# Eight attention heads: where the neighbour sums, the projection and the mixing stand among the tiles' score products and transposes

### What does this kernel compute?

```python
def gat_layer(x, graph, W, b):
    h = x @ W
    s = jnp.einsum('bnd,bmd->bnm', h, h) * graph
    s = jnp.where(s == 0.0, NEG_INF, s)
    a = jax.nn.softmax(s, axis=2)
    return jnp.einsum('bnm,bmd->bnd', a, h) + b
heads = jax.vmap(lambda W, b: gat_layer(flow_x, graph, W, b))(Wh, bh)   # 8 heads, W 64 x 128
...
x = jax.nn.leaky_relu(cat, negative_slope=0.01)
out = gat_layer(x, graph, W_out, b_out)
return jax.nn.leaky_relu(out, negative_slope=0.01)
```

### Which lines change?

In `unit(h)` on TensorE, all that is not score or transposes is placed between a tile's score product and its transposes; before, it stood behind the transposes. The eight steps of the sums come as (0, 1), (2, 3, 4) and (5, 6, 7) at tiles 5, 7 and 1 of the following heads; before as (0, 1), (2), (3, 4), (5), (6), (7) at tiles 4, 5, 6, 7, 0 and 1. The last head takes (2) to (7) at its tile 7. `post` goes from tile 2 to tile 3; `mix` stays at tile 5. On ScalarE the exponential of a tile comes first at tiles 1, 5 and 7, `copy_sum` is at tile 1, and `copy_y` stands ahead of the copy of the transposed tile.

```diff
@@ TensorE, unit(h)
                 for i in range(NT):
                     score(h, i, xt, y[h // 2 % 2])
+                    if i == 1 and h >= 2:
+                        head_sum(h - 2, (5, 6, 7))
+                    if i == 3 and h >= 2:
+                        post(h - 2)
+                    if i == PROJECT_AT and h % 2 == 1 and h < LAST:
+                        pe.wait_ge(at.masked, 8 * h + i)
+                        project((h + 1) // 2, [at.ps_score[place[(h + 1) // 2, "pair"] % 2][:, c] for c in halves])
+                    if i == 5 and h >= 2:
+                        mix(h - 2)
+                    if i == 5 and h >= 1:
+                        head_sum(h - 1, (0, 1))
+                    if i == 7 and h >= 1:
+                        head_sum(h - 1, (2, 3, 4) if h < LAST else (2, 3, 4, 5, 6, 7))
                     if i >= LAG:
                         at.pe_turn(pe, h, i - LAG, ident)
                     elif h >= 1:
                         at.pe_turn(pe, h - 1, NT - LAG + i, ident)
-                    if h >= 2 and i < 2:
-                        head_sum(h - 2, (6 + i,))
-                    if h >= 2 and i == 2:
-                        post(h - 2)
-                    if i == PROJECT_AT and h % 2 == 1 and h < LAST:
-                        pe.wait_ge(at.masked, 8 * h + i)
-                        project((h + 1) // 2, [at.ps_score[place[(h + 1) // 2, "pair"] % 2][:, c] for c in halves])
-                    if h >= 2 and i == 5:
-                        mix(h - 2)
-                    if h >= 1 and i >= 4:
-                        head_sum(h - 1, ((0, 1), (2,), (3, 4), (5,) if h < LAST else (5, 6, 7))[i - 4])
@@ ScalarE, unit(h)
                 for i in range(NT):
-                    if i == 2 and h >= 2:
+                    exp_first = (h >= 2 and i in (1, 5)) or (h >= 1 and i == 7)
+                    if exp_first:
+                        at.act_exp(act, h, i)
+                    if i == 1 and h >= 2:
                         copy_sum(h - 2)
+                    if i == PROJECT_AT and h % 2 == 1 and h < LAST:
+                        pair = (h + 1) // 2
+                        copy_y(pair, at.ps_score[place[pair, "pair"] % 2][:, halves[0]])
                     if i >= LAG:
                         at.act_untie(act, h, i - LAG)
                     elif h >= 1:
@@
                     if i == 3 and h >= 2:
                         for q in range(2):
                             leaky(h - 2, q, banks[1 - q])
-                    at.act_exp(act, h, i)
-                    if i == PROJECT_AT and h % 2 == 1 and h < LAST:
-                        pair = (h + 1) // 2
-                        copy_y(pair, at.ps_score[place[pair, "pair"] % 2][:, halves[0]])
+                    if not exp_first:
+                        at.act_exp(act, h, i)
```

### Where does the old version spend its time?

The page is one execution under the profiler, slowest core; times in us unless marked ns, Lnnn a source line. Parts: engine busy times, 40 slices in busy tenths (PEclk is TensorE's granted clock), DMA queues, the critical chain, the costliest instruction groups (busy, mean ns, idle before and its releaser), DMA issues.

```text
span 449.2 us, 7856 instructions; the slowest of 8 cores (446.6 to 449.2 us)
## 1 busy us (share of the span) xinstructions
PE 390.7 (87%) x3058; PEld 195.1 (43%) x3058; DVE 312.5 (70%) x572; ACT 307.1 (68%) x474; POOL 164.2 (37%) x140
## 2 busy tenths in 40 slices
PE   7765999988985789999999999999998899689684
PEld 6653333333332244444444444444443356356453
DVE  4659788999947697667666676757521955785693
ACT  5557888998834596675767685858542856885783
POOL 3202797999932254443333342434310001000003
PEclk9956799999996999999999999999998999799988
DMA  6780000000000000000000000000000000000001
GB/s 146 226 143 5 1 1 0 0 1 0 1 2 1 0 1 1 1 1 1 2 1 1 0 2 1 1 0 1 1 2 0 2 1 0 1 1 1 1 2 23
DMA packets 9332, 6.56 MB, mean 15 GB/s; under 512 B 7120, under 2 KB 8272, under 8 KB 9296
## 3 DMA queue, kind: packets, MB, share of 16 engines
q1 hardware_dynamic: 9296, 6.07, 5.9%
HBM read 5.81 MB, written 0.26 MB: 14 GB/s over the span
## 4 chain that ended last, share of the span: by engine, by line
PE 43%; DVE 13%; ACT 7%; issue 5%; DVEq 0%; POOL 0%; ACTq 0%
PE bank L699 10%; PE bank L850 10%; DVE l_prob L644 5%; PE bank L672 5%; PE bank L711 3%; PE bank L1443 2%; DVE l_pt L691 2%; ACT l_prob L1604 2%; ACT l_prob L1610 2%; PE bank L882 2%; PE bank L1428 2%; PE bank L867 2%; ACT l_prob L651 1%; PE bank L843 1%; PE bank L1402 1%
## 5 line engine op out<-in xcount | busy, mean ns | idle before, releaser
L644 DVE CUSTOM_DVE_ANT_0 l_prob<-bank,mask 128x1024 f32<-128x1024 f32 x72 | 87.8, 1222 | 53.5 <-PE bank L850 52.8
L662 POOL TENSOR_SCALAR l_prob<-l_prob,l_rowinv 128x1024 f32<-128x1024 f32 x64 | 71.6, 1119 | 113.7 <-DVE l_rowinv L658 113.6
L651 ACT ACTIVATE l_prob<-l_prob,l_negmax 128x1024 f32<-128x1024 f32 x72 | 82.8, 1151 | 18.8 <-DVE l_negmax L644 18.8
L160 POOL TENSOR_TENSOR l_r<-l_r,l_ex 128x1024 f32<-128x1024 f32 x32 | 75.8, 2390 | 34.2 <-ACT l_ex L532 34.1
L850 PE MATMUL bank<-y,xt 64*128 64x512 f32 x256 | 71.0, 631 | 1.5 <-DVE y L988 1.0
L684 ACT ACTIVATE l_pt<-bank 128x512 f32<-128x512 f32 x72 | 43.0, 597 | 42.1 <-PE bank L672 41.5
L672 PEld LDWEIGHTS bank<-ident,l_prob 64*128 64x128 f32 x1152 | 46.5, 138 | 53.1 <-issue 45.4
L672 PE MATMUL bank<-ident,l_prob 64*128 64x64 f32 x1152 | 48.8, 224 | 9.3 <-DVE l_pt L691 8.7
L699 PE MATMUL bank<-l_pt,twin 128*64 128x512 f32 x224 | 56.6, 607 | 0.0
L691 DVE COPY l_pt<-bank 128x512 f32<-128x512 f32 x72 | 48.5, 673 | 7.8 <-PE bank L672 7.8
L476 DVE TENSOR_TENSOR l_u<-l_r,l_ps_d 128x1024 f32<-128x1024 f32 x32 | 39.0, 1218 | 12.1 <-PE l_ps_d L177 8.7
(11 more groups left out here) (286 smaller groups left out, 555.1 us busy)
## 6 DMA issues: line engine op xcount, KB each, us to landing
pairs<-in_adj_dram SPq DMA_DIRECT2D x4, 1024.0 KB, 12.9
l_ww<-in_L_gnn_Wh_dram SPq DMA_DIRECT2D x2, 256.0 KB, 18.4
x<-in_x_dram SPq DMA_DIRECT2D x1, 256.0 KB, 3.0
l_r<-in_L_gnn_H_dram SPq DMA_DIRECT2D x1, 256.0 KB, 3.4
l_wo<-in_L_gnn_W_out_dram SPq DMA_DIRECT2D x1, 256.0 KB, 16.9
out_dram<-x SPq DMA_DIRECT2D x1, 192.0 KB, 2.3
l_w_in<-in_L_gnn_W_dram SPq DMA_DIRECT2D x2, 32.0 KB, 2.6
l_fcw<-in_L_gnn_fcW_dram SPq DMA_DIRECT2D x2, 32.0 KB, 5.3
```

The costliest lines, as they stand in the source:

```text
L160: nc.gpsimd.tensor_tensor(r[s % 4][:], r[s % 4][:], ex[s % 2][:], ALU.add).then_inc(S["t_done"], 1)
L644: self.nc.vector.tensor_tensor_reduce(out=self.prob[i % 4][:], in0=score, in1=mask, scale=-1.0, scalar=3.0e38, op0=ALU.add, op1=ALU.min, a ...
L651: self.nc.scalar.activation(self.prob[i % 4][:], self.prob[i % 4][:], ACT.Exp, bias=self.negmax[:, c], scale=-1.0, accum_out=self.rowsum[: ...
L662: self.nc.gpsimd.tensor_scalar(self.prob[i % 4][:], self.prob[i % 4][:], self.rowinv[:, i % 4:i % 4 + 1], 1.0, ALU.mult, ALU.mult).then_in ...
```

### How fast was the old version?

| | |
|---|---|
| median of 3 executions | 452.38 us (451.96 to 479.75) |
| span of the profiled execution, slowest core | 449.2 us |
| span of the eight cores | 446.6 to 449.2 us |
| granted TensorE clock, mean of the cores of each die | 0.950 and 0.951 |
| busy share of the span: TensorE, VectorE, ScalarE, GpSimd | 87%, 70%, 68%, 37% |
| scores of the eight heads (L850) | first starts at 149.6 us, last at 322.7 us |

### What happened to the run time?

Change in run time: -1.7%.

The changed kernel takes 444.0 us in the median (443.4 to 445.6) against 452.45 us for the kernel before, measured beside it. The ratio is 0.9832, with a 95% interval of 0.9806 to 0.9858: about 7.6 us less, between 6.4 and 8.8. The ratio compares fast executions alone, without one of the kernel before that took 479.75 us; the two medians differ by 8.4 us. The profiled execution spans 441.6 us on its slowest core (before: 449.2).

The account below looks back on a forecast made before the run. TensorE was taken to set the time while the heads run. Gains of three times 1.5, two times about 1.2, 0.7 and 0.3 us made 7.9, less half a microsecond 7.4: 445.0 us, range 442.0 to 449.0.

Parts of the forecast that it names:

- TensorE as the limit: While the heads run, TensorE sets the time, busy for 18.99 and 19.82 of 20 us in two stretches.
- The price of an excursion, 0.35 us a group: Each TensorE trip to the sums and back costs 0.35 us; six become three in a middle head, 1.05 us less.
- The waits: TensorE's waits of 0.83 us for a copy and 0.18 before the post product; about 0.6 us left after.
- Plain heads at 1.5 us: Three heads without projection were each to become 1.5 us shorter, a middle one taking about 21.5 us.
- Projecting heads at 1.2: Two heads with projection were each to gain about 1.2 us, since the second copies collide there.
- Head 1 at 0.7 and the last head at +0.3: Head 1 was to gain 0.7 us by two excursions fewer, the last head about 0.3.
- The forecast wait among the last transposes: In the last head, six sums in one piece leave its last transposes waiting on each other's copies; gain about 0.3 us.
- The way to the other side: Groups of 2.7 us starve VectorE, each long group gives a microsecond of waits back, and the time is 455 us.
- the half microsecond taken off at the end: Half a microsecond deducted from the summed gain of 7.9 us for waits that the walk misses, leaving 7.4 us.

### Why was the prediction right in its number and partly wrong in its split?

**The main cause.** TensorE sets the time of the eight heads, and the change shortens each of the later ones: 23.03 to 21.73 us without projection, 23.96 to 22.84 with it, 7.7 us over the stage, as much as the measured difference (ratio 0.9832, that is 7.6 us). Two things do it: the post product and the sums now stand where TensorE would otherwise wait for VectorE's copy, and the sums come in three groups a head, not six. By the distances between starts, the 1.30 us of a plain head (one without projection) are about 1.0 us less waiting around the post product, 0.93 us from three excursions to the sums fewer (from scores and transposes to the sums and back), and 0.63 us given back behind the long groups. The first is the larger net part: with the post product alone put back behind the transposes of tile 2, a plain head took 22.40 us, so 0.67 us hang on its place, and the wait of 0.83 us before the transposes of tile 1 was back at 0.81. A head with projection lost only 0.16 us by it. Over the eight heads it was 3.0 us of the 7.7. The remaining 0.35 us of waiting was, in the trace of before, the delay of the post product behind the transposes of its tile (0.84 us from their start instead of 0.49). It is gone in the trace after and nearly so in that run (0.52 us); that it comes from ScalarE's earlier copy of the sums was read, not tried alone.

**TensorE as the limit: right.** It is busy for 19.85 of 20 us in both windows after.

**The price of an excursion, 0.35 us a group: right in size, wrong in what it brings.** The trace after has 0.35 to 0.39 us. But the prediction multiplied it by three groups fewer and called the result, 1.05 us, the core of a head's gain. With five groups in the new place and ScalarE's order fitted to them the kernel took 444.38 us, the same as with three, and a plain head 21.91 us: two excursions more cost 0.18 us, not 0.7 to 0.8. Behind a long group comes a tile without one, whose transposes meet the copy still under way (1.07 us from score to transposes instead of 0.86); neighbouring tiles with short groups don't have that. Net of this the three excursions fewer are worth about 0.3 us of the 1.30, by an estimate from these prices.

Why an excursion costs anything stays open. The Trainium skill, page "TensorE: Matmul & The Clock Gate", Part 3, states that a weight load overlaps matmuls under way only when its row group differs. Scores and transposes work in two halves of 64 rows and the sums on all 128. But by that rule taken alone the loads inside a group of sums would be held up as well, and there the traces show no loss: a further sum costs 0.86 us, as much as a score product does in its two halves.

**The waits: about right in what they save, too low on both sides.** The prediction saw 0.83 and 0.18 us of waits and kept "about 0.6 us" in the new order, 0.4 us less. By the distances between starts they were 1.4 us (the post product's 0.35, and 1.91 less 0.86 at the transposes of tile 1) and became 1.03: 0.40 around the post product and 0.63 behind the groups. So the saving is the same 0.4, but the prediction had no term for the post product's place as such. It did not say why the wait there shrinks: VectorE gets the score of tile 3 before the post product and not after it.

**Plain heads at 1.5 us: a little too high (1.30). Projecting heads at 1.2: 1.12.** ScalarE's new order is what keeps the latter: with TensorE's new order and ScalarE's order of before they took 26.5 us and the kernel 452.25 us, and TensorE waited 1.74 us in each for ScalarE's copy of the projected values.

**Head 1 at 0.7 and the last head at +0.3: 1.91 and -0.35.** The step that failed is the count of the sums' steps: head 1 now does five instead of six and the last head eleven instead of ten, 0.86 us moved from one to the other, which cancels in the sum. Without it they are 1.05 and 0.51. Nor is head 1's gain one of grouping in the main: with its four groups unchanged and only put between score and transposes it gained 0.73 us, since they cover a wait of 0.58 us before the transposes of tile 4. The forecast wait among the last transposes is there (0.89 us), but with the six sums taken behind the transposes the stretch from the last head's first score to the product that spreads the output was 42.02 us instead of 42.03: the wait only moves.

**The way to the other side did not come about, but it was real for half of the change.** VectorE was to starve behind long groups and cost a microsecond each. With the three long groups in the old place, behind the transposes, that happened: 24.70 us a head, 462.3 us in all. Between score and transposes VectorE has a fresh score to mask while the group runs, and two scores follow freely.

That the sum came within 1 us of the result is in part luck. The plain and projecting heads were put 0.76 us too high together (6.9 for 6.14), head 1 and the last head 0.56 us too low (1.0 for 1.56), and the half microsecond taken off at the end stood for no wait in particular.

### What carries over to other kernels?

In this kernel it paid to put a long piece of the limiting engine's work behind the instruction that feeds the next engine, and ahead of the one that needs that engine's answer; with the same groups of sums behind the transposes, and the post product and ScalarE's order as before, a head took 24.70 us instead of 21.73. Grouping work to save excursions is worth their price less the wait of the tile without a group that comes behind a group (0.39 and 0.21 us here), so look at those tiles before counting the groups. When the order of one engine changes, follow each copy that a product waits for on the other engines: with ScalarE's order left as it was, TensorE waited 1.74 us for one of its copies in two heads, and the whole gain was gone (452.25 us).

### What did the runs show of the hardware that was not expected?

With ScalarE's order left as before, TensorE stood idle for 1.74 us once in head 3 and once in head 5, in a stage where it is otherwise busy for 19.3 to 19.9 of 20 us. In 14 of these 16 gaps on the eight cores the granted clock fell from 1.00 to 0.50 (2.4 to 1.2 GHz) for 3.4 us, not in the gap but up to 1.4 us after work had resumed (1.06 us on one core), and the head took 26.5 us. Behind the other two the clock stayed at 1.00, and the head took 24.8 us. So of the 3.6 us that such a head lost against 22.84, 2.0 come from the gap and 1.6 from the clock. In the run with five groups and the change's ScalarE order a gap of 1.2 us in each of six heads left the granted clock at 1.00 on all cores. The size of one gap does not tell all, though: ahead of head 0, two gaps of 0.78 and 0.98 us with 2 us between them were followed by the same drop on two of the eight cores, in the kernel before and in the kernel after, and on the other six by none. The Trainium skill, page "TensorE: Matmul & The Clock Gate", Part 1, says of this clock that the throttled state is the default and that activity releases it; the trace agrees in that the clock came back to 1.00 behind 3.43 us in which TensorE was busy throughout.
